# Scatter stage of a two-layer graph kernel: paced row transfers, and node numbers placed by GpSimd copies

**Profile.** How to read it: one execution, slowest core, us unless ns; L and a number is a source line. 1 busy time by engine, 2 the same in 40 slices (tenths; PEclk the granted TensorE clock), 3 DMA queues, 4 the chain that set the end, 5 groups by cost and what they waited for, 6 DMA issues and landing times.

```text
span 3957.7 us, 63127 instructions
## 1 busy us (share of the span) xinstructions
PE 2767.7 (70%) x20446; PEld 1988.9 (50%) x20446; DVE 2395.6 (61%) x4644; ACT 1877.8 (47%) x6123; POOL 1943.5 (49%) x1876
## 2 busy tenths in 40 slices
PE   3343566374756647565608572999999999999998
PEld 2112343142433324343305340777877777788888
DVE  7575688264745646565409880455555555688887
ACT  0232347263645546455408451455554455566664
POOL 5786606635444354454660475577777777100000
PEclk8555667687888878787859775999999999999999
DMA  3655513534343343433550596999999999777771
GB/s 118 197 163 157 154 34 98 172 92 140 102 132 110 100 136 109 125 120 106 160 158 1 175 282 206 316 342 347 357 341 339 339 345 341 232 222 222 222 222 58
DMA packets 551829, 751.11 MB, mean 190 GB/s; under 512 B 192202, under 2 KB 427806, under 8 KB 551498
## 3 DMA queue, kind: packets, MB, share of 16 engines
q1 hardware_dynamic: 422458, 439.00, 37.4%
q0 software_dynamic: 96160, 291.60, 19.9%
q10 hardware_dynamic: 32880, 16.39, 1.4%
HBM read 500.16 MB, written 246.06 MB: 189 GB/s over the span
## 4 chain that ended last, share of the span: by engine, by line
PE 54%; another core or an unknown queue 16%; DVE 10%; issue 9%; ACT 9%; DMA 0%; DVEq 0%; SPq 0%; ACTq 0%
PE bank L1622 10%; PE bank L1649 9%; PE bank L1045 9%; PE bank L1631 5%; PE bank L1026 5%; PE bank L1640 4%; PE bank L940 4%; ACT row_base L694 3%; ACT work L733 3%; PE bank L1616 2%; DVE parts L849 2%; PE bank L1997 1%; PE bank L987 1%; DVE qm L1341 1%
## 5 line engine op out<-in xcount | busy, mean ns | idle before, releaser
L615 POOL DMA_INDIRECT table_s<-ring,place x1612 | 1753.0, 1087 | 833.4 <-issue 452.1
L733 ACT CAST work<-bank 128x392 bf16<-128x392 f32 x784 | 361.3, 498 | 753.4 <-remote 508.2
L1026 PE MATMUL bank<-xres 128*128 128x98 bf16 x3136 | 263.8, 219 | 645.7 <-issue 320.5
L694 ACT ACTIVATE row_base<-row_base 128x196 f32<-128x196 f32 x1414 | 495.8, 355 | 195.0 <-DVE row_base L786 147.9
L786 DVE TENSOR_TENSOR row_base<-bank,among_all 128x784 f32<-128x784 f32 x202 | 196.1, 971 | 621.3 <-remote 346.2
L1026 PEld LDWEIGHTS bank<-xres 128*128 128x128 bf16 x3136 | 182.6, 103 | 737.3 <-issue 339.9
L1045 PE MATMUL bank<-parts,work 128*128 128x384 bf16 x2401 | 503.2, 368 | 0.0
L1684 ACT COPY exT<-bank 128x384 f32<-128x384 f32 x596 | 268.6, 483 | 452.9 <-PE bank L1640 219.9
L1622 PE MATMUL bank<-kT,G 128*128 128x512 f32 (+2 forms) x1192 | 477.1, 509 | 3.0 <-ACT kT L1677 2.5
L1649 PE MATMUL bank<-kv_rows,exT 128*128 128x129 f32 x3576 | 476.0, 279 | 0.5 <-issue 0.2
L1725 DVE TENSOR_REDUCE gmax<-bank 128x1 f32<-128x384 f32 (+1 forms) x400 | 301.1, 753 | 235.5 <-PE bank L1622 155.8
(11 more groups left out here) (299 smaller groups left out, 4088.9 us busy)
## 6 DMA issues: line engine op xcount, KB each, us to landing
kv_rows<-table_s SPq DMA_DIRECT2D x196, 816.0 KB
ring<-in_kv SPq DMA_DIRECT2D x278, 512.0 KB
kv_rows<-table_s SPq DMA_DIRECT2D x204, 408.0 KB, 4.0
ring<-in_kv POOLq DMA_DIRECT2D x124, 512.0 KB
table_s<-ring,place POOLq DMA_INDIRECT x1612
G<-G_dram SPq DMA_DIRECT2D x400, 64.0 KB
G_dram<-gst ACTq DMA_DIRECT2D x50, 256.0 KB
x_dram<-xres ACTq DMA_DIRECT2D x5, 640.0 KB
```

What stands on the lines that cost most here:

```text
L615: pool.indirect_dma_start(out=m["table_s"], out_offset=bass.IndirectOffsetOnAxis(ap=m["place"][0:n, i, k:k + 1], axis=0), in_=m["ring"][0: ...
L694: last = nc.scalar.activation(at, at, ACT.Identity, accum_out=m["place_f"][:, i % 2, h * STREAMS // 2 + k:h * STREAMS // 2 + k + 1])
L733: nc.scalar.copy(m["blocks"][:, t % 2, :, at:at + 4 * GN].rearrange("p h (g w) -> p g h w", w=GN), m["bank"][4 + e % 2][:, 0:4 * GW].rearr ...
L1026: last = pe.matmul(m["bank"][4 + e % 2][:, g * GW:(g + 1) * GW], m["hot_l"][:, k, x * 4 + g, :], m["hot_w"][:, k, x * 4 + g, :], start=(g ...
```

**Starting point.**

| | before |
| --- | --- |
| time, median of 3 | 3203.98 us |
| span of the profiled execution (one execution, under the profiler) | 3957.7 us |
| scatter stage in it, from the first loads of rows | about 77 to 2206 us |
| nodes stage | about 2206 to 2469 us |
| second layer and output | about 2469 to 3958 us |
| busy PE, VectorE, ScalarE, GpSimd | 70%, 61%, 47%, 49% |
| 16 DMA engines, mean rate | 190 GB/s |
| DMA packets, of them under 512 B | 551829, 192202 |

**Task.**

```python
# N = 6250 nodes, E = 206250 edges (dst sorted), D = 128; kv = two attribute arrays of E x 128 f32
edge_index = jnp.stack([src, dst])
h = jnp.maximum(_layernorm(x), 0.0)
x = x + gcn(h)          # relu(LN(segment_sum((h @ W_lin @ W_gcn)[src] * norm, dst) + b_gcn)), norm from degrees of dst
h = jnp.maximum(_layernorm(x), 0.0)
x = x + attention(h)    # 4 heads; the attention is grouped by edge_index[0] = src:
#   q = h @ Wq + bq;  k = edge_attr_128 @ Wk + bk;  v = edge_attr_128_n2 @ Wv + bv
#   score = <q[src], k> * scale; softmax over the edges of one src; agg = segment_sum(v * attn, src); agg @ Wo + bo
return x
```

**Patch.**

1. In the scatter stage each of GpSimd's eight row transfers of a step waits for a count of `ranked` (half steps of PE), along the piecewise linear schedule `SENT_BY` = (0, 0), (56, 38), (202, 114) in rank steps and sent steps, less 3 half steps. The second layer's pacing is the same as before, written as a function. The nodes stage stays without pacing.
2. The node numbers are put into the ring by a GpSimd copy (128 x 8 floats) one step ahead, in every step; before, this was done in the last 63 steps only, and the other 139 steps had the 4-byte DMAs on SyncE's queue.

```diff
-AHEAD = {"l1_summed": 2}
+AHEAD = {"l1_summed": 2, "ranked": 3}
...
-def load_numbers(m, sp, i):
-
-    u, first = i % KRING, STREAMS - columns(i)
-    sp.dma_start(m["ring"][:, u, first:STREAMS, KEY_AT:KEY_AT + 1], m["sources"][:, i, first:STREAMS].rearrange("p (s a) -> p s a", a=1),
-                 allow_slow_non_contiguous=True).then_inc(m["rows_loaded"][u], 16)
+def set_numbers(m, pool, i):
+
+    v, at = i % KRING, STREAMS - columns(i)
+    need(pool, m["rows_sent"][v], sent_before(i))
+    pool.tensor_copy(m["ring"][:, v, at:STREAMS, KEY_AT:KEY_AT + 1], m["sources"][:, i, at:STREAMS].rearrange("p (s a) -> p s a", a=1)).then_inc(m["keys_ready"], 1)
...
 def scatter_rows(m, pool, i, paced):
 
     u, first = i % KRING, STREAMS - columns(i)
-    for j in (i + 1,) if LATE <= i + 1 < STEPS else ():
-        v, at = j % KRING, STREAMS - columns(j)
-        need(pool, m["rows_sent"][v], sent_before(j))
-        pool.tensor_copy(m["ring"][:, v, at:STREAMS, KEY_AT:KEY_AT + 1], m["sources"][:, j, at:STREAMS].rearrange("p (s a) -> p s a", a=1)).then_inc(m["keys_ready"], 1)
+    if i + 1 < STEPS:
+        set_numbers(m, pool, i + 1)
     pool.wait_ge(m["places_ready"], i + 1)
     if i < LATE:
-        pool.wait_ge(m["rows_loaded"][u], 48 * (i // KRING + 1))
+        pool.wait_ge(m["rows_loaded"][u], 32 * (i // KRING + 1))
     else:
         pool.wait_ge(m["late_loaded"][u], 32 * ((i - LATE) // KRING + 1))
-        pool.wait_ge(m["keys_ready"], i - LATE + 1)
+    pool.wait_ge(m["keys_ready"], i + 1)
     for k in range(first, STREAMS):
         n = TAIL if i == STEPS - 1 and k == STREAMS - 1 else P
         if paced:
-            name, per_step, since = paced
-            need(pool, m[name], int(((i - since) * STREAMS + k) * per_step / STREAMS) - AHEAD[name])
+            name, count = paced
+            need(pool, m[name], count(i, k))
...
+    def released(s, k):
+
+        at = s + k / STREAMS
+        (r0, s0), (r1, s1) = next(p for p in zip(SENT_BY, SENT_BY[1:]) if at <= p[1][1])
+        return int(2 * (r0 + (at - s0) * (r1 - r0) / (s1 - s0))) - AHEAD["ranked"]
...
     def sync(sp):
         for i in range(POOL_STEPS[0] + KRING):
             load_rows(m, sp, i, m["rows_loaded"])
-            if i == 0:
-                sp.wait_ge(m["ones_ready"], 1)
-            load_numbers(m, sp, i)
...
+        pool.wait_ge(m["row_base_ready"], 1)
+        set_numbers(m, pool, 0)
         for i in range(POOL_STEPS[0]):
-            scatter_rows(m, pool, i, None)
+            scatter_rows(m, pool, i, ("ranked", released))
...
             load_rows(m, sp, i, m["rows_loaded"])
-            load_numbers(m, sp, i)
```

More of the change, by code:

```diff
@@ L1343, in queries @@
             last.then_inc(m["q_ready"][u], 1)
-        for u in range(KRING):
-            dve.wait_ge(m["rows_loaded"][u], 48 * (SHIFT_STEPS // KRING + 1))
+        dve.wait_ge(m["keys_ready"], SHIFT_STEPS + 1)
         for stage in range(8):
@@ L1401, in residual @@
             act.dma_start(node_tiles(m["x_dram"])[:, part(b), :], m["xres"][:, part(b), :]).then_inc(m["x_stored"], 16)
-        for u in range(KRING):
-            act.wait_ge(m["rows_loaded"][u], 48 * (SHIFT_STEPS // KRING + 1))
+        act.wait_ge(m["keys_ready"], SHIFT_STEPS + 1)
         nc.scalar.mul(m["query_bias"][:, :], m["qscale"][:, :], m["w"]["bq"][:, 0:1])
@@ L1604, in gpsimd, with released @@
     def gpsimd(pool):
+        def released(i, k):
+            return int(((i - POOL_STEPS[1]) * STREAMS + k) * ROWS_EVERY / STREAMS) - AHEAD["l1_summed"]
         for i in range(POOL_STEPS[1], STEPS):
-            scatter_rows(m, pool, i, ("l1_summed", ROWS_EVERY, POOL_STEPS[1]))
+            scatter_rows(m, pool, i, ("l1_summed", released))
             if POOL_STEPS[1] < i < STEPS - KRING + 1:
```

**Outcome.** Change in run time: +0.88%.

| | before | after |
| --- | --- | --- |
| time, median | 3203.47 us (4 runs, 3201.07 to 3205.41) | 3231.48 us (4 runs, 3228.29 to 3233.98) |
| ratio, 95% interval | | 1.0088, 1.0074 to 1.0102 |
| span of the profiled execution | 3957.7 us | 3231.1 us |

What follows compares the result with a forecast made beforehand. It took no engine as full in the scatter stage, PE being stalled by bursts and tiny packets, and the second layer as PE-bound. 70 us gained less about 8 us net gave 3204 - 62 = 3142 us, range 3070 to 3200.

Steps and rivals of the forecast that it cites:

- The step that failed: Scatter stage: 100 to 200 us of stalls left in a timed run, some 40% removed by the change, 70 us gained.
- the rate without transfers: Scatter stage, 2100 to 2200 us: PE does 752 matmuls per 100 us with no transfers, against 469 from 1000 to 1500.
- The bursts: Scatter stage: GpSimd waits 472.8 us for PE at key gathers, then sends what piled up; the change halves the burst rate.
- Tiny packets as a cost: Scatter stage: instruction fetches stand behind queued packets; the change removes 26,600 tiny ones of 54,496 on that queue there.
- The copies: GpSimd gets 139 copies; 22 lie on its path in the nodes stage, about 0.5 us each, 11 us lost.
- The first key gather: GpSimd in the scatter stage: this gather comes later, its cost counted together with copies as about 8 us net.
- about 8 us net: Loss for GpSimd's copies and the later first key gather together, set against 70 us gained.
- the 20 us that I gave as the way to the slower side: Copies, transfers moved into the scatter stage's quiet end and a late first key gather add up to 20 us.
- The rival: Timed runs have hardly any stalls; copies, moved transfers and a late first key gather add 20 us: 3224 us; slower 0.11.
- quiet end: End of the scatter stage, where GpSimd idled 159.8 us; the change would move transfers into it.

**Why the prediction was wrong.**

**The main cause.** The kernel is bound, until its second layer starts, by the instruction stream of GpSimd: 1088 row transfers of at least 0.97 us with 0.30 us between them, and 25 gathers. It was so before the change: profiled once more, the unchanged kernel has GpSimd waiting for nobody longer than 1.0 us between its first key gather and the second layer, and PE waiting 83.4 us for the table. The change puts more into that stream, 137 copies, and six waits of 13.5 us in all by which the schedule holds transfers back. Each half alone was measured: the copies cost 17.8 us, the pacing 12.6 us, both together 28.0 us (3203.47 to 3231.48). In the traces without stalls the second layer starts 21.8 us later (1798.4 against 1776.6 us) and then takes the same 1431 to 1433 us. The trace of before is from a chip on which this kernel takes some 4 us longer, which is most of what is missing to 28.

**The step that failed** was "I estimate 100 to 200 us of such stalls left in a timed run, and that the change removes some 40%: 70 us". The 70 us gained do not exist. Profiled a second time, the unchanged kernel had a span of 3208.1 us instead of 3957.7, and PE did 752 matmuls per 100 us from 600 to 1000 us with all transfers running, just the rate that I had taken for the rate without transfers. The bursts, GpSimd's waits for PE (472.8 us there, 2.1 in the second trace) and the stalls of up to 68.6 us belonged to one execution. I had seen that the span exceeded the timed median by 754 us, and had put most of the stalls down to the profiler; what I did not draw from it is that, once they were gone, the order of the engines could be another. It was: the wait at the gathers that made GpSimd look like the engine with time to spare was a product of a slowed PE.

**Tiny packets as a cost.** Also wrong. The prediction had the 26,600 packets of 4 bytes hold up the instructions. With the 4-byte DMAs left out altogether, and no copies in their place, the kernel before kept its time (ratio 0.9998, 0.9989 to 1.0007). They used queue time that nobody waited for.

**The copies.** I priced only 22 of them, 11 us in the nodes stage, where GpSimd's path is nearly the stage's. The size of the whole was too small and its place too narrow: all copies together cost 17.8 us, since GpSimd is the path in the scatter stage too. By the traces (the one of before being from the chip that is 4 us slower), the kernel with the copies alone falls behind by 8.0 us up to the end of the scatter stage (912th transfer) and by 5.2 us in the nodes stage. One more copy per step added 31.2 us to the changed kernel, and 39.5 us against the kernel with the copies and without pacing. The same doubling in the second layer alone added nothing (0.9998).

**The first key gather.** The direction was right (later). It was part of "about 8 us net", and part of the 20 us that I gave as the way to the slower side. The gather goes out 20.7 us later (504.9 for 484.2 us): the schedule holds six transfers back for 13.5 us, and the last transfers before the gather then meet long operations of VectorE, 3.47 us each, which in the kernel before fall on the transfers behind it (4.8, 4.6 and 3.7 us there; 4.5, 4.6 and 3.7 us here). That second part is no loss to the stream, and 25 transfers later it is gone. The pacing costs 12.6 us alone and 8.3 us on top of the copies. With 12 half steps of slack instead of 3 that loss was gone (3223.15 us, as without pacing).

**The rival** had the right sign and nearly the right story: no stalls in timed runs, then copies, transfers moved into the quiet end and the gather add up to 3224 us. 3231 came. The copies cost more than was put down for them, and there was no quiet end to move transfers into: GpSimd's wait of 159.5 us that marked it is not in the second trace of the unchanged kernel either, where its longest wait for the node numbers is 0.3 us. By the 754 us between span and median it should have been the likeliest case, not one in nine.

**What stays open.** The first set of copies costs 17.8 us and a second one 39.5. The traces say where the difference is, up to the 1088th transfer. The first set takes 75.1 us of GpSimd's time, but the transfers take 42.4 us less than before (1268.2 for 1310.6) and the idle gaps ahead of them 21.9 us less (321.9 for 343.8): so a copy fills part of a gap, and it seems to wait for VectorE in a transfer's stead. With the second set the gaps shrink no further (321.4) and the transfers are longer again (1288.1). Which of its meetings with VectorE the stream would have had without a copy can't be said copy by copy. Why one profiled execution of the kernel before was 754 us too long isn't known either: neither the 4-byte packets (pacing alone, span 3212.0 us) nor the unpaced transfers (copies alone, 3220.1 us) nor both (before again, 3208.1 us) brought it back.

**What to carry to other kernels.**

Hold the span of a profiled execution against the timed median before anything else; where they differ by more than a few per cent, profile again, or read from the page only counts and the shortest durations, never who waits for whom. Before moving work onto an engine, add up its instructions with the gaps between them: GpSimd showed 49% busy in the stretched page and 66% in the clean one, and was the bound until the second layer. Tiny DMAs on a queue that nobody waits for can be free, and the neat copy that replaces them dear. The way to make this kernel faster lies in what slows GpSimd: some 100 us less of VectorE's comparisons within SBUF (194 times 0.53 us) made the transfers 56.8 us shorter and the kernel 53.6 us faster.

**What the runs showed of the hardware.**

- VectorE's operations with two SBUF operands lengthen GpSimd's DMA issues and copies. The issue of a transfer of 128 rows took 0.97 us with VectorE idle or on operands from PSUM (113 of them, 0.97 to 0.98); beside 16-bit comparisons within SBUF for example 1.46 and 1.59, beside f32 operations of 3.47 us up to 4.8. A copy of 128x8 took 0.21 and 0.98 us. Making one such comparison half as wide (1.22 to 0.69 us, 194 of them) shortened the kernel by 53.6 us although VectorE itself was not the bound.
- 144,561 packets less, nearly all of 4 bytes, out of 551,829, made no measurable difference to this kernel (ratio 0.9998, 0.9989 to 1.0007), whose DMA engines moved 234 GB/s on average.
- One profiled execution out of two of the same kernel was 754 us (24%) longer than the timed median, with idle times of up to 68.6 us on PE and 21.1 us on ScalarE that ended for no reason that the profile shows; the other agreed with its timed run.
